# SiLU through ScalarE's Silu, and new instruction orders, in a fused macaron block

## The diff under test

Silu instead of tanh and a pass, and the orders.

ScalarE evaluates `Silu` of the gate chunk directly from PSUM; the VectorE pass that followed `tanh` is gone, and the gate bank is released by ScalarE. The dequantised `up` weights lose their factor 0.5. The lists of parts of all five engines and the assignment of products to the banks are new. The sums of the softmax (`acc`) are on GpSimd before and after.

```diff
-                elif name == "tanh":
+                elif name == "silu":
                     sc.wait_ge(mul_done[w].sem, mul_done[w].of(i, c - 1))
                     sc.wait_ge(gate_done[w].sem, gate_done[w].of(i, c + 1))
-                    sc.activation(th[SIDE[w]][:, (CH * par + c) % 2], bd[BANK["gate", w, c]][:], ACT.Tanh, scale=0.5)\
-                        .then_inc(tanh_done[w].sem, 1)
+                    sc.activation(th[SIDE[w]][:, (CH * par + c) % 2], bd[BANK["gate", w, c]][:], ACT.Silu)\
+                        .then_inc(silu_done[w].sem, 1)
...
-                "gate": lambda i, b, c: (sg_done[b].sem, sg_done[b].of(i, c + 1)),
+                "gate": lambda i, b, c: (silu_done[b].sem, silu_done[b].of(i, c + 1)),
...
-            ve.tensor_scalar(dequantised[:, 1], up_i[:], SCALE, 0.5, ALU.mult, ALU.mult).then_inc(dequant_done.sem, 1)
+            ve.tensor_scalar(dequantised[:, 1], up_i[:], SCALE, None, ALU.mult).then_inc(dequant_done.sem, 1)
...
-                elif name == "sg":
+                elif name == "mul":
                     if i == 0 and w == "ffn1" and c == 0:
                         other_weights()
-                    t = th[SIDE[w]][:, (CH * par + c) % 2]
-                    ve.wait_ge(tanh_done[w].sem, tanh_done[w].of(i, c + 1))
-                    ve.scalar_tensor_tensor(t, t, 1.0, bd[BANK["gate", w, c]][:], ALU.add, ALU.mult).then_inc(sg_done[w].sem, 1)
-                elif name == "mul":
...
-                    ve.wait_ge(sg_done[w].sem, sg_done[w].of(i, c + 1))
+                    ve.wait_ge(silu_done[w].sem, silu_done[w].of(i, c + 1))
```

Two of the five orders, before and after:

```diff
 PE_ORDER = (
-    (2, "max", 0, 0), (5, "up", "ffn2", 2), (1, "down", "ffn1"), (2, "v"), (4, "lnT", "gelu"), (2, "max", 0, 1),
-    (3, "pv", 0), (2, "max", 1, 0), (5, "down", "ffn2"), (4, "w1", 0), (4, "w1", 1), (4, "w1", 2), (4, "w1", 3),
-    (1, "lnT", "attn"), (2, "max", 1, 1), (4, "w2"), (2, "nmT", 0), (1, "qk", 0), (0, "lnT", "ffn1"), (2, "main", 0, 0),
-    (3, "pv", 1), (2, "nmT", 1), (1, "qk", 1), (2, "main", 0, 1), (3, "wo"), (4, "lnT", "ffn2"), (0, "gate", "ffn1", 0),
-    (0, "gate", "ffn1", 1), (2, "main", 1, 0), (0, "up", "ffn1", 0), (0, "gate", "ffn1", 2), (4, "gate", "ffn2", 0),
-    (0, "up", "ffn1", 1), (2, "main", 1, 1), (4, "gate", "ffn2", 1), (4, "up", "ffn2", 0), (0, "up", "ffn1", 2),
-    (4, "up", "ffn2", 1), (4, "gate", "ffn2", 2),
+    (5, "up", "ffn2", 0), (5, "gate", "ffn2", 2), (5, "up", "ffn2", 1), (1, "up", "ffn1", 1), (1, "gate", "ffn1", 2),
+    (1, "up", "ffn1", 2), (2, "max", 0, 0), (1, "down", "ffn1"), (3, "main", 1, 0), (2, "v"), (5, "up", "ffn2", 2),
+    (4, "lnT", "gelu"), (2, "max", 0, 1), (5, "down", "ffn2"), (3, "main", 1, 1), (3, "pv", 0), (2, "max", 1, 0),
+    (4, "w1", 0), (4, "w1", 1), (2, "nmT", 0), (4, "w1", 2), (4, "w1", 3), (1, "lnT", "attn"), (2, "max", 1, 1), (4, "w2"),
+    (1, "qk", 0), (0, "lnT", "ffn1"), (2, "main", 0, 0), (3, "pv", 1), (2, "main", 0, 1), (2, "nmT", 1), (4, "lnT", "ffn2"),
+    (1, "qk", 1), (3, "wo"), (4, "gate", "ffn2", 0), (0, "up", "ffn1", 0), (4, "gate", "ffn2", 1), (0, "gate", "ffn1", 0),
+    (0, "gate", "ffn1", 1),
 )
 SC_ORDER = (
-    (4, "gelu", 3), (1, "lnh", "attn"), (0, "lnx", "ffn1"), (2, "blkk", 1), (2, "nmx", 0), (0, "lnh", "ffn1"),
-    (2, "exp", 0, 0), (4, "lnx", "ffn2"), (2, "nmx", 1), (2, "exp", 0, 1), (4, "lnh", "ffn2"), (0, "tanh", "ffn1", 0),
-    (0, "tanh", "ffn1", 1), (2, "exp", 1, 0), (1, "blkq", 0), (4, "tanh", "ffn2", 0), (0, "tanh", "ffn1", 2),
-    (4, "tanh", "ffn2", 1), (2, "exp", 1, 1), (3, "lnx", "gelu"), (4, "tanh", "ffn2", 2), (2, "u"), (1, "blkk", 0),
-    (1, "blkq", 1), (3, "lnh", "gelu"), (1, "vx"), (0, "lnx", "attn"), (3, "gelu", 0), (3, "gelu", 1), (3, "gelu", 2),
+    (2, "blkk", 0), (3, "exp", 1, 1), (1, "lnx", "attn"), (4, "gelu", 0), (2, "nmx", 0), (4, "gelu", 1), (4, "gelu", 2),
+    (4, "gelu", 3), (1, "lnh", "attn"), (0, "lnx", "ffn1"), (2, "blkk", 1), (2, "exp", 0, 0), (0, "lnh", "ffn1"),
+    (4, "lnx", "ffn2"), (2, "nmx", 1), (4, "lnh", "ffn2"), (2, "exp", 0, 1), (4, "silu", "ffn2", 0), (4, "silu", "ffn2", 1),
+    (0, "silu", "ffn1", 0), (0, "silu", "ffn1", 1), (1, "blkq", 0), (0, "silu", "ffn1", 2), (2, "u"),
+    (4, "silu", "ffn2", 2), (3, "lnx", "gelu"), (2, "exp", 1, 0), (1, "blkq", 1), (1, "vx"), (3, "lnh", "gelu"),
 )
```

More of the change, by code:

```diff
@@ L98 @@
+    (4, "gelu", 3), (1, "lnh", "attn"), (0, "lnx", "ffn1"), (2, "blkk", 1), (2, "exp", 0, 0), (0, "lnh", "ffn1"),
+    (4, "lnx", "ffn2"), (2, "nmx", 1), (4, "lnh", "ffn2"), (2, "exp", 0, 1), (4, "silu", "ffn2", 0), (4, "silu", "ffn2", 1),
+    (0, "silu", "ffn1", 0), (0, "silu", "ffn1", 1), (1, "blkq", 0), (0, "silu", "ffn1", 2), (2, "u"),
+    (4, "silu", "ffn2", 2), (3, "lnx", "gelu"), (2, "exp", 1, 0), (1, "blkq", 1), (1, "vx"), (3, "lnh", "gelu"),
 )
 POOL_ORDER = (
-    (5, "rs", "ffn2"), (0, "rs", "ffn1"), (3, "xb"), (3, "acc", 0, 0), (2, "add", 0), (4, "ux"), (2, "add", 1),
@@ L101 @@
-    (4, "rs", "gelu"), (3, "acc", 0, 1), (3, "acc", 1, 0), (1, "rs", "attn"), (4, "lo", "gelu"), (3, "acc", 1, 1),
-    (2, "nm", 0), (1, "lo", "attn"), (2, "us"), (2, "nm", 1),
+    (3, "xb"), (4, "rs", "gelu"), (3, "acc", 0, 1), (0, "rs", "ffn1"), (4, "ux"), (1, "rs", "attn"), (4, "lo", "gelu"),
+    (3, "acc", 1, 0), (2, "nm", 0), (3, "acc", 1, 1), (1, "lo", "attn"), (2, "nm", 1), (2, "us"), (4, "rs", "ffn2"),
+    (1, "add", 0), (2, "acc", 0, 0), (1, "add", 1),
 )
 SP_ORDER = (
-    (0, "load"), (6, "store"), (3, "vdma"),
+    (7, "store"), (4, "vdma"), (0, "load"),
@@ L256, in build @@
         up_done = {b: count(f"up_{b}", CH) for b in FFN}
-        tanh_done = {b: count(f"tanh_{b}", CH) for b in FFN}
-        sg_done = {b: count(f"sg_{b}", CH) for b in FFN}
+        silu_done = {b: count(f"silu_{b}", CH) for b in FFN}
         mul_done = {b: count(f"mul_{b}", CH) for b in FFN}
```

## What the kernel has to compute

```python
def ffn(x):                                    # w_gate, w_up: (384, 128) int32; w_down: (128, 384) int32
    gate = einsum('bsd,hd->bsh', x, w_gate / 127)
    up = einsum('bsd,hd->bsh', x, w_up / 127)
    return einsum('bsh,dh->bsd', silu(gate) * up, w_down / 127)

# x: (32, 256, 128) f32; layernorm without weights
x = x + 0.5 * ffn(layernorm(x))                # "ffn1"
x = x + block(layernorm(x))                    # block: layernorm, rotary attention with 16 heads of 8 and a causal
                                               # window of 125, residual, layernorm, 128 -> 512 -> 128 with exact
                                               # gelu ("gelu"), residual
x = x + 0.5 * ffn(layernorm(x))                # "ffn2"
```

## Where the time went without the edit

| | |
|---|---|
| time, median of 3 runs | 793.9 us (792.66 to 793.97) |
| time of the profiled execution | 793.78 us |
| its span | 791.7 us |
| granted TensorE clock, mean | 0.972 of full speed |
| TensorE matmuls busy | 715.8 us (90%) |
| VectorE busy | 546.2 us (69%) |
| ScalarE busy | 547.1 us (69%) |
| GpSimd busy | 571.9 us (72%) |
| chain that ended last | PE 78%, ACT 9%, DVE 7%, issue 3%, POOL 2% |

### Profiler output for the unedited kernel

How to read it: one execution, slowest core, us unless ns; L and a number is a source line. 1 busy time by engine, 2 the same in 40 slices (tenths; PEclk the granted TensorE clock), 3 DMA queues, 4 the chain that set the end, 5 groups by cost and what they waited for, 6 DMA issues and landing times.

```text
span 791.7 us, 26721 instructions
## 1 busy us (share of the span) xinstructions
PE 715.8 (90%) x10848; PEld 582.8 (74%) x10848; DVE 546.2 (69%) x1282; ACT 547.1 (69%) x974; POOL 571.9 (72%) x841
## 2 busy tenths in 40 slices
PE   2488799999999999999999999999999999898775
PEld 1366677888888878788878788788878888676553
DVE  5375766876877777777868777778868676665432
ACT  2246748878878687778788686878688785857332
POOL 4137889987878796978878796968778787968310
PEclk9888989999999999999999999999999999999897
DMA  4000101001010101010010101010010101010000
GB/s 145 14 17 13 27 5 25 6 18 27 15 29 10 34 3 35 10 31 13 16 29 16 29 2 39 7 32 12 15 29 2 29 1 29 3 27 4 14 14 13
DMA packets 55609, 16.66 MB, mean 21 GB/s; under 512 B 37696, under 2 KB 54976, under 8 KB 55488
## 3 DMA queue, kind: packets, MB, share of 16 engines
q1 hardware_dynamic: 55488, 14.95, 8.1%
HBM read 6.54 MB, written 4.19 MB: 14 GB/s over the span
## 4 chain that ended last, share of the span: by engine, by line
PE 78%; ACT 9%; DVE 7%; issue 3%; POOL 2%; DMA 0%; ACTq 0%; DVEq 0%; SPq 0%; POOLq 0%
PE D L576 11%; PE D L507 9%; PE bx L632 8%; PE bx L604 8%; PE D L669 8%; PE bo L644 6%; PE D L509 6%; PE D L508 6%; PE D L562 4%; PE bx L543 3%; ACT L496 2%; PE bx L627 2%; ACT pT L479 2%; PE D L658 2%; ACT act L496 2%
## 5 line engine op out<-in xcount | busy, mean ns | idle before, releaser
L781 DVE TENSOR_REDUCE nm<-bx 128x8 f32<-128x512 f32 (+4 forms) x160 | 146.2, 964 | 66.4 <-PE bx L549 59.6
L391 POOL TENSOR_TENSOR psum<-psum,pT 128x368 f32<-128x368 f32 (+1 forms) x192 | 162.4, 846 | 7.5
L479 ACT ACTIVATE pT<-bx 128x1872 f32<-128x1872 f32 x64 | 111.9, 1748 | 22.3 <-PE bx L549 13.3
L733 DVE SCALAR_TENSOR_TENSOR th<-th,D 128x512 f32<-128x512 f32 x96 | 64.6, 685 | 48.1 <-ACT th L462 47.8
L576 PE MATMUL D<-wdown,act 128*128 128x128 f32 x768 | 92.9, 277 | 4.4 <-DVE act L740 4.3
L576 PEld LDWEIGHTS D<-wdown,act 128*128 128x128 f32 x768 | 89.1, 192 | 9.6 <-DVE th L733 3.4
L393 POOL TENSOR_TENSOR psum<-pT 128x128 f32<-128x128 f32 (+2 forms) x160 | 88.1, 568 | 0.0
L462 ACT ACTIVATE th<-D 128x512 f32<-128x512 f32 x96 | 55.5, 592 | 40.1 <-PE D L509 35.3
L604 PE MATMUL bx<-kT,qblk 32*128 32x156 f32 (+3 forms) x2048 | 77.8, 289 | 4.8 <-DVE nm L781 4.8
L740 DVE TENSOR_TENSOR act<-th,D 128x512 f32<-128x512 f32 x96 | 64.5, 683 | 21.4 <-PE D L509 21.2
L604 PEld LDWEIGHTS bx<-kT,qblk 32*128 32x128 f32 x2048 | 69.0, 187 | 11.0 <-DVE nm L781 5.6
(11 more groups left out here) (134 smaller groups left out, 1700.8 us busy)
## 6 DMA issues: line engine op xcount, KB each, us to landing
x_in<-in_x SPq DMA_DIRECT2D x16, 256.0 KB, 2.8
vblk<-vn SPq DMA_DIRECT2D x256, 16.0 KB, 1.8
out_y<-x SPq DMA_DIRECT2D x16, 256.0 KB, 2.3
w<-in_w SPq DMA_DIRECT2D x2, 256.0 KB, 5.2
bconst<-in_bconst SPq DMA_DIRECT2D x1, 414.0 KB, 4.6
fconst<-in_fconst SPq DMA_DIRECT2D x1, 276.0 KB, 4.1
gate_i<-in_w_gate SPq DMA_DIRECT2D x1, 192.0 KB, 2.5
up_i<-in_w_up SPq DMA_DIRECT2D x1, 192.0 KB, 2.5
```

The source lines that it names most:

```text
L391: pool.tensor_tensor(to, to, p[0], ALU.add).then_inc(acc_done.sem, 1)
L479: sc.activation(pT[w][:, :, at:at + wide], bxv[:, :, 0:wide], ACT.Exp, scale=HD ** -0.5).then_inc(exp_done.sem, 1)
L733: ve.scalar_tensor_tensor(t, t, 1.0, bd[BANK["gate", w, c]][:], ALU.add, ALU.mult).then_inc(sg_done[w].sem, 1)
L781: ins = ve.tensor_reduce(nm[w][:, run[0]:run[-1] + 1].rearrange("p b g -> p g b"), bxv[:, :, at:at + wide * len(run)].rearrange("p g (b c) ...
```

## Forecast, written ahead of the run

The prediction took TensorE to bound the steady part; 4.5 us saved there, plus 2.7 and 2.7 at the ends, less 3 for extra table loads, made 7 us and a forecast of 787 us, range 774 to 804.

## On the chip

Slower: a run takes 8.3% more time than it did.

The changed kernel takes 859.51 us (857.52 to 860.68, 4 runs) against 793.58 us: a ratio of 1.083, 95% interval 1.0807 to 1.0853. It is slower.

The account below looks back on a forecast made before the run.

Parts of the forecast that it names:

- TensorE bounds the step, and matmuls fill 43.40 of 44.00 us: Steady part: TensorE's work is unchanged, so little can come back; half the idle time expected, 0.3 us in 15 steps, 4.5 us.
- The cap: Steady part: the most a step can give back, about 0.6 us of idle matmul time, 10 us over 16 steps.
- The VectorE pass goes, 64.6 us, mostly off the path: VectorE: 96 passes of 685 ns removed, 64.6 us in all or 4.1 us per step, mostly off the path.
- The early release of the gate banks: Gate bank: free one VectorE pass and one handover earlier than before.
- Silu lasts as long as tanh: ScalarE's gate activation: silu should take the same time as tanh, 592 ns.
- Four table loads per step instead of two, of 1.283 us: ScalarE's new order: silu and exp taken to need different tables, adding 2 x 1.283 us of loads per step.
- The loads take ScalarE to about 36.8 us of 44, still below TensorE: Steady step: added table loads raise ScalarE's busy time to about 36.8 us of 44, still below TensorE.
- The strongest way to slower: Added loads before exp and silu: TensorE waits half of 2.57 us in 16 steps, 808 us; slower by over 0.2%: chance 0.28.
- the 7 us of gain: Whole kernel: predicted net saving, 4.5 us from the steady part plus 2.7 + 2.7 - 3 at the ends.
- The ends give 2.4 us net: Start and last 47 us: passes leaving the path save about 2.7 us at each end; extra table loads take about 3 back.

## Looking back

### Why the prediction was wrong

The main cause of the slowdown is that ScalarE loads a function's table only after the wait for its operand is over, and that the new orders put four such late loads per step in series with TensorE: before gelu, before the first exp, which follows gelu, before silu, and before the third exp, which follows the silus. In the changed kernel one step of the steady part takes 47.69 us, against 44.00 before. With every load started ahead of its wait by a one-column activation, and nothing else altered, it takes 44.22, and the whole kernel 801.37 us instead of 859.51. This accounts for 58 of the 66 us. In the kernel before, which has only the loads of gelu and of the first exp, the same treatment gave a step of 43.22 us and 779.91 us in all.

The 3.69 us per step divide as follows, by differences of measured steps:

| | us per step |
|---|---|
| changed kernel, its loads behind their waits (47.69) against ahead of them (44.22) | 3.47 |
| of it, silu's load and the one that brings exp back (46.60 with tanh in silu's place, which needs neither) | 1.1 |
| of it, gelu's and the first exp's load, which the kernel before has too (45.20 with these two alone ahead) | 2.5 |
| less what the loads behind their waits cost before (44.00 against 43.22) | -0.78 |
| the rest: loads ahead in both kernels (44.22 against 43.22) | 1.00 |

The two middle terms come from different runs and add up to 3.6, near the 3.47. Point by point:

- TensorE bounds the step, and matmuls fill 43.40 of 44.00 us. This held for before, and TensorE's work stayed the same. But near fullness caps the gain only; it says nothing of how late ScalarE may start before TensorE waits. The cap was somewhat low as well: the kernel before with its loads ahead gains 0.78 us per step, 1.6% in all.
- The VectorE pass goes, 64.6 us, mostly off the path. It went, and VectorE's busy time fell by 51.4 us, from 546.2 to 494.8. One pass per step did stand in the chain of the kernel before, 0.70 us between tanh and TensorE's next product (rows below). A step with all loads ahead is still 1.00 us longer than the kernel before under the same treatment, so no gain from it is left to see. The early release of the gate banks does matter within the new orders: with tanh and the pass put back in them the kernel took 886.51 us, against 833.32 with tanh and no pass.

```profile
422.81 0.61 ACT th L462
423.44 0.70 DVE th L733
...
424.18 0.50 PE D L507
```

- Silu lasts as long as tanh. It does: 594 against 592 ns.
- Four table loads per step instead of two, of 1.283 us. Right: 67 against 30 loads in all, of 1283 ns. That tanh and exp share a table and silu and exp don't is what the loads show: none stood between tanh and exp, one at each change between silu and exp. The Trainium skill, page "ScalarE: Activation LUTs", section "Table sets: the hidden batching unit", tells the same of exp and tanh; the trace agrees. It also says to group calls by set and not by function. Grouping did bring seven loads per step down to four here, but not the time, as told below. The section gives about 2.7 us for a load. In these traces the load takes 1.28 us and the next activation starts 0.01 to 0.02 us after it, also where ScalarE had been busy until the load, so the smaller number is the one to use here.
- The loads take ScalarE to about 36.8 us of 44, still below TensorE. This is the step that failed. The busy time came out as said (36.92 us), but it was taken as the price of a load, and the forecast put the four loads at nothing in the steady part. What they cost here is latency: ScalarE had been idle for 2.14, 2.58, 1.30 and 0.40 us before its four loads and used none of it. The same step with the loads moved forward has more ScalarE work, 37.71 us, and is 3.47 us shorter.
- The strongest way to slower named this mechanism, the loads in front of exp and silu while TensorE waits, at 808 us. Its price for the two added loads, half of 2.57 us per step, was near the 1.1 measured. What it left out is the other pair: the new orders exposed gelu's and the first exp's load too, 2.5 us per step against 0.78 for them in the old ones. With the open rest of 1.00 us that makes 2.7 us per step, or 44 us in sixteen, and with the 7 us of gain that the 808 us still counted on it is about the way to 859.51. How much slack the new orders leave behind each load could not be read from the trace of before, and that should have widened the range upward.
- The ends give 2.4 us net. They lost instead: the stretch ahead of the eleven full steps grew from 169.5 to 184.2 us, the one behind them from 137.5 to 146.6. With all four loads ahead of their waits they are 173.5 and 138.5, so most of this too was the late loads.

Silu by itself, in the orders of before, was measured too: 846.9 us, with seven loads per step since those orders mix gates and exps. So the grouping of the silus in the new ScalarE order did cut the loads from seven to four, and the kernel with fewer loads is the slower one of the two. A load's place counts for more than the number of loads. But place is not idle time alone: in that kernel five of the seven loads stood directly behind other work, and the chain ran through ScalarE and four of them for 13.5 us on end. There it was their length that cost, and there was no idle time to move them into.

What stays open is the last 1.00 us per step: whether the new orders by themselves, or the two added loads though ahead of their waits, take it. TensorE's idle time is 0.52 us in that step against 0.11, and the busy time of the same matmuls is longer, 43.70 against 43.11 us. With tanh in silu's place, so with two loads, the new orders also had 43.90 us of matmul time; this points to the orders for the longer matmul time, but no run parts the two.

### What to carry to other kernels

Before a function is swapped on ScalarE, write down in which order the functions follow one another over a whole step and mark each change of table; then ask of each load not only how busy ScalarE is, but whether it has been idle just before it and who waits behind it. A load with no idle time ahead of it costs its length if ScalarE is on the path; one behind a wait can cost it even where ScalarE is far from full. Where an engine is idle ahead of a load, a one-column activation of the coming function, placed ahead of the wait, moves the load into the idle time for about 0.2 us. It was worth 58 us of 860 here, and 13 of 793 in the kernel before. New orders that were laid out for cheaper operations should be costed with these loads as part of the operation that needs them, since a delay on the path comes back in every step: two loads that cost 0.78 us per step in the old orders cost 2.5 in the new.

### What the runs showed of the hardware that was not expected

A table load is bound to the activation that needs it, including its wait: 31 loads at exp had 76.7 us of idle ScalarE time ahead of them, 76.6 of it for TensorE. The profile's chain hides part of such a load under "issue" (1.21 of 1.28 us at 418.23). In the changed kernel's step 2.8 of the 3.5 us that the chain calls "issue" were table loads, so most of the rise of "issue" from 3% to 8% is theirs. A one-column activation took 203 ns, and the 63 loads that it drew forward still took 1283 ns on average. TensorE's granted clock also fell in some steady steps of a slower kernel: with the old SiLU in the new orders it was 1.00 in a step of 49.29 us, in which matmuls were busy for 43.99, and 0.97 in one of 50.91, in which they were busy for 45.56.
